# Attention and feed-forward on one core: scores paired with maxima of the other rows, three places for probabilities, v weighed in one block

## What was changed

The two sides of a maxima pair and of a score pair are no longer issued together: each score is issued next to a maxima matmul of the other half of TensorE's rows. v is weighed in one block of 512 queries, for the step s - 2 instead of s - 1, and stands between side 1 and side 0 of the maxima of `k` = 0. `pr` has places for three steps, the copy of the sums of a unit is made one step later, and a copy of the setup on ScalarE is made earlier.

```diff
--- before.py
+++ after.py
@@ -161,7 +161,7 @@
         qx = sb("qx", [P, NG, 2, QH], FP32R)
         kx = sb("kx", [P, NG, 2, N], FP32R)
         vst = sb("vst", [P, 2, KT, NG, HG, VW])
-        pr = sb("pr", [P, 4, 2, QH])
+        pr = sb("pr", [P, 6, 2, QH])
         mx = sb("mx", [P, 2, 2, 2 * QT, 2])
         negm = sb("negm", [P, 32])
         mt = sb("mt", [P, 32])
@@ -653,6 +653,8 @@
                 act.wait_ge(part2_ready if n == 1 else part1_ready, parts_of(1))
                 act.dma_start(q_dram[0, 0, :, :, n].rearrange("g s e j t -> (e j) (g s) t"),
                               qkp[:, 0, n % 2, 0:QH].bitcast(FP32)).then_inc(q_stored[0], 16)
+            act.wait_ge(setup_mm, 2)
+            nc.scalar.copy(dn_y[:, 1, :], ps[:, 4, :]).then_inc(setup_copied, 1)
             act.wait_ge(q_stored[0], QST)
             for side in range(2):
                 for rep in range(PARTS):
@@ -666,8 +668,6 @@
                 nc.scalar.copy(kx[rows, 1:NG, :, :].rearrange("p g j t -> p g (j t)"),
                                kx[rows, 0:1, :, :].rearrange("p g j t -> p g (j t)").bitcast(FP32)
                                .to_broadcast([ROWS - PROD, NG - 1, 2 * N])).then_inc(ones_copied, 1)
-            act.wait_ge(setup_mm, 2)
-            nc.scalar.copy(dn_y[:, 1, :], ps[:, 4, :]).then_inc(setup_copied, 1)
 
             def read_piece(n):
                 (kind, half), b = PIECES_OF_BATCH[n % NPIECES], n // NPIECES + 1
@@ -706,11 +706,11 @@
             for s in range(TOTAL):
                 for n in range(HG):
                     act.wait_ge(exp_scores, HG * s + n + 1)
-                    if n == 0 and s > 1:
-                        act.wait_ge(pv_done, s - 1)
-                    nc.scalar.activation(pr[:, 2 * (s % 2) + n // 2, n % 2, :],
+                    if n == 0 and s > 2:
+                        act.wait_ge(pv_done, s - 2)
+                    nc.scalar.activation(pr[:, 2 * (s % 3) + n // 2, n % 2, :],
                                          ps[:, SCORE_BANKS[scores.place("s", s, n)], :], ACT.Exp).then_inc(exp_done, 1)
-                    if n == 1 and s % STEPS == 0 and s > 0:
+                    if n == 1 and s % STEPS == 1 and s > 1:
                         copy_o(s // STEPS - 1)
                 if piece_at(s + LEAD) is not None:
                     read_piece(piece_at(s + LEAD))
@@ -1032,54 +1032,49 @@
                     by, count = before
                     pe.wait_ge({"max": max_read, "exp": exp_done, "piece": piece_read}[by], count)
 
-            def max_pair(c, k):
+            def max_side(c, k, side):
                 u, r = c // STEPS, c % STEPS
                 g, j, t = u % NG, r // QT, r % QT
-                if c == STEPS and k == 0:
-                    pe.wait_ge(ones_copied, 2)
-                    pe.wait_ge(zeros_ready, 4)
-                if r == 0 and k == 0:
-                    pe.wait_ge(q_loaded[g], LOAD * (u // NG + 1))
-                    if u // NG % 2 == 0:
-                        pe.wait_ge(k_loaded[g], LOAD * (u // (2 * NG) + 1))
-                place_read(maxima.before("max", c, k))
+                if side == 1:
+                    if c == STEPS and k == 0:
+                        pe.wait_ge(ones_copied, 2)
+                        pe.wait_ge(zeros_ready, 4)
+                    if r == 0 and k == 0:
+                        pe.wait_ge(q_loaded[g], LOAD * (u // NG + 1))
+                        if u // NG % 2 == 0:
+                            pe.wait_ge(k_loaded[g], LOAD * (u // (2 * NG) + 1))
+                    place_read(maxima.before("max", c, k))
                 banks = ps[:, MAX_BANKS[maxima.place("max", c, k)], :]
-                for side in range(2):
-                    nc.tensor.matmul(banks[:, side, :], side_rows(qx, SROWS, side)[:, g, j, t * P:(t + 1) * P],
-                                     side_rows(kx, SROWS, side)[:, g, j, k * 512:(k + 1) * 512],
-                                     start=True, stop=True).then_inc(max_scores, 1)
-
-            def score_pair(s, j):
+                nc.tensor.matmul(banks[:, side, :], side_rows(qx, SROWS, side)[:, g, j, t * P:(t + 1) * P],
+                                 side_rows(kx, SROWS, side)[:, g, j, k * 512:(k + 1) * 512],
+                                 start=True, stop=True).then_inc(max_scores, 1)
+
+            def score(s, n):
                 u, kt = s // STEPS, s % STEPS
-                g = u % NG
-                if kt == 0 and j == 0:
+                g, j, side = u % NG, n // 2, n % 2
+                if kt == 0 and n == 0:
                     pe.wait_ge(m_loaded[u % 2], MLOAD * (u // 2 + 1))
-                for side in range(2):
-                    place_read(scores.before("s", s, 2 * j + side))
-                for side in range(2):
-                    nc.tensor.matmul(ps[:, SCORE_BANKS[scores.place("s", s, 2 * j + side)], :],
-                                     side_rows(kx, ROWS, side)[:, g, j, kt * P:(kt + 1) * P],
-                                     side_rows(qx, ROWS, side)[:, g, j, :],
-                                     start=True, stop=True).then_inc(exp_scores, 1)
-
-            def weigh_v(s, part):
+                place_read(scores.before("s", s, n))
+                nc.tensor.matmul(ps[:, SCORE_BANKS[scores.place("s", s, n)], :],
+                                 side_rows(kx, ROWS, side)[:, g, j, kt * P:(kt + 1) * P],
+                                 side_rows(qx, ROWS, side)[:, g, j, :],
+                                 start=True, stop=True).then_inc(exp_scores, 1)
+
+            def weigh_v(s):
                 u, kt = s // STEPS, s % STEPS
                 b, g = u // (2 * NG), u % NG
-                if kt == 0 and part == 1:
+                if s < 0:
                     return
-                t = slice(0, QH) if kt == 0 else slice(part * QH // 2, (part + 1) * QH // 2)
-                if part == 0:
-                    pe.wait_ge(exp_done, HG * (s + 1))
+                pe.wait_ge(exp_done, HG * (s + 1))
                 if kt == 0:
                     pe.wait_ge(o_bank_free, u + 1)
                     if s % BATCH == 0 and s > 0:
                         pe.wait_ge(piece_split, splits_before(piece_of("v", b, 1) + 1))
                 for h in range(HG):
-                    last = nc.tensor.matmul(ps[32 * h:32 * h + VW, 5, t], vst[:, b % 2, kt, g, h, :],
-                                            pr[:, 2 * (s % 2) + h // 2, h % 2, t],
-                                            start=(kt == 0), stop=(kt == STEPS - 1 and part == 1))
-                if kt == 0 or part == 1:
-                    last.then_inc(pv_done, 1)
+                    last = nc.tensor.matmul(ps[32 * h:32 * h + VW, 5, :], vst[:, b % 2, kt, g, h, :],
+                                            pr[:, 2 * (s % 3) + h // 2, h % 2, :],
+                                            start=(kt == 0), stop=(kt == STEPS - 1))
+                last.then_inc(pv_done, 1)
 
             def make_piece(n):
                 (kind, half), b = PIECES_OF_BATCH[n % NPIECES], n // NPIECES + 1
@@ -1160,29 +1155,29 @@
                     project_out(n // 3 - 1)
 
             for c in range(LEAD):
-                max_pair(c, 0)
-                max_pair(c, 1)
+                for k in range(2):
+                    for side in (1, 0):
+                        max_side(c, k, side)
                 if piece_at(c) is not None:
                     make_piece(piece_at(c))
             for s in range(TOTAL):
-                if s + LEAD < TOTAL:
-                    max_pair(s + LEAD, 0)
-                score_pair(s, 0)
-                if s > 0:
-                    weigh_v(s - 1, 0)
-                if s + LEAD < TOTAL:
-                    max_pair(s + LEAD, 1)
-                score_pair(s, 1)
-                if s > 0:
-                    weigh_v(s - 1, 1)
+                for j in range(2):
+                    score(s, 2 * j)
+                    if s + LEAD < TOTAL:
+                        max_side(s + LEAD, j, 1)
+                    if j == 0:
+                        weigh_v(s - 2)
+                    if s + LEAD < TOTAL:
+                        max_side(s + LEAD, j, 0)
+                    score(s, 2 * j + 1)
                 if s == TOTAL - 1:
                     project_out(2)
                     transpose_x1(0)
                 if piece_at(s + LEAD) is not None:
                     make_piece(piece_at(s + LEAD))
                 beside_attention(s - (TOTAL - 11))
-            weigh_v(TOTAL - 1, 0)
-            weigh_v(TOTAL - 1, 1)
+            weigh_v(TOTAL - 2)
+            weigh_v(TOTAL - 1)
 
             pe.wait_ge(exp_done, HG * TOTAL)
 
```

## The program it belongs to

```
B, N, E = 4, 1024, 128; H = 16; d = 8
qkv = layernorm(x) @ W_qkv + b_qkv          # q, k, v: (B, N, H, d)
energy = einsum('bqhe,bkhe->bqhk', q, k)
attn = softmax(energy, axis=-1) / sqrt(E)
out = einsum('bihv,bvhd->bihd', attn, v).reshape(B, N, E)
x = x + layernorm(out @ W_out + b_out)
x = x + layernorm(feed_forward(layernorm(x)))
```

## Baseline

| | before |
|---|---|
| time, median of 3 runs | 867.04 us (866.89 to 867.27) |
| the profiled execution | 866.02 us, span 864.2 us |
| TensorE (PE) matmuls busy | 771.4 us, 89% |
| VectorE (DVE) busy | 709.0 us, 82% |
| ScalarE (ACT) busy | 655.2 us, 76% |
| GpSimd (POOL) busy | 259.7 us, 30% |
| granted TensorE clock, 100 to 770 us | 1.00 |
| chain that ended last | PE 83%, ACT 8%, issue 4%, DVE 4% |
| row maxima, VectorE (L840) | 512 reduces, mean 1224 ns; idle before them 91.2 us |
| exponentials, ScalarE (L711) | 1024, mean 595 ns; idle before them 95.3 us |

### Profiler output for the unedited kernel

The page is one execution under the profiler, slowest core; times in us unless marked ns, Lnnn a source line. Parts: engine busy times, 40 slices in busy tenths (PEclk is TensorE's granted clock), DMA queues, the critical chain, the costliest instruction groups (busy, mean ns, idle before and its releaser), DMA issues.

```text
span 864.2 us, 17436 instructions
## 1 busy us (share of the span) xinstructions
PE 771.4 (89%) x6564; PEld 344.6 (40%) x6564; DVE 709.0 (82%) x954; ACT 655.2 (76%) x1201; POOL 259.7 (30%) x327
## 2 busy tenths in 40 slices
PE   4178999999999999999999999999999999899995
PEld 2033333333333343333333433333333333346874
DVE  6487899999998878999998789999999999456672
ACT  2504888888888878888888888888888888777674
POOL 5512433633333458443301210000000000023664
PEclk9557999999999999999999999999999999999999
DMA  7921111163231102453300002422200001010101
GB/s 195 157 61 35 37 43 44 43 189 67 44 67 44 44 20 91 138 138 86 52 23 15 13 13 69 115 44 43 44 19 19 20 19 34 8 39 31 46 25 49
DMA packets 35540, 49.33 MB, mean 57 GB/s; under 512 B 13955, under 2 KB 23428, under 8 KB 34438
## 3 DMA queue, kind: packets, MB, share of 16 engines
q1 hardware_dynamic: 31074, 37.07, 18.4%
q0 software_dynamic: 2592, 9.44, 3.3%
q10 hardware_dynamic: 1796, 1.76, 0.8%
HBM read 32.25 MB, written 15.99 MB: 56 GB/s over the span
## 4 chain that ended last, share of the span: by engine, by line
PE 83%; ACT 8%; issue 4%; DVE 4%; POOL 1%; DMA 1%; ACTq 0%; POOLq 0%; DVEq 0%
PE ps L1078 32%; PE ps L1048 22%; PE ps L1060 18%; ACT pr L711 5%; PE ps L1203 3%; PE ps L1197 2%; DVE mx L840 2%; PE ps L1099 2%; ACT kx L666 1%; PE ps L1004 1%; PE ps L1140 1%; PE ps L1009 1%; DMA q_parts<-qkp 1%; PE ps L1127 1%; POOL rs L593 0%
## 5 line engine op out<-in xcount | busy, mean ns | idle before, releaser
L840 DVE TENSOR_REDUCE mx<-ps 128x2 f32<-128x1024 f32 x512 | 622.3, 1224 | 91.2 <-PE ps L1048 80.9
L711 ACT ACTIVATE pr<-ps 128x512 f32<-128x512 f32 x1024 | 556.5, 595 | 95.3 <-PE ps L1060 94.5
L1078 PE MATMUL ps<-pr,vst 128*9 128x256 f32 (+1 forms) x3840 | 311.6, 396 | 0.0
L1048 PE MATMUL ps<-kx,qx 62*128 62x512 f32 x1024 | 259.2, 505 | 28.1 <-ACT dn_y L670 19.0
L1060 PE MATMUL ps<-qx,kx 64*128 64x512 f32 x1024 | 225.2, 424 | 44.8 <-ACT pr L711 44.7
L1048 PEld LDWEIGHTS ps<-kx,qx 62*128 62x128 f32 x1024 | 98.0, 189 | 253.9 <-issue 206.0
L1060 PEld LDWEIGHTS ps<-qx,kx 64*128 64x128 f32 x1024 | 109.2, 184 | 95.0 <-ACT pr L711 73.8
L551 POOL CAST mparts<-mt 128x32 fp32r<-128x32 f32 x32 | 6.7, 211 | 415.9 <-DVE mt L855 415.9
L1078 PEld LDWEIGHTS ps<-pr,vst 128*9 128x9 f32 x3840 | 57.0, 88 | 118.5 <-issue 62.3
L692 ACT COPY osb<-ps 128x512 f32<-128x512 f32 x32 | 18.8, 586 | 24.4 <-PE ps L1078 24.4
L1203 PE MATMUL ps<-wdn,wst 128*128 128x128 f32 x256 | 32.6, 278 | 0.8 <-ACT wst L729 0.8
(11 more groups left out here) (102 smaller groups left out, 393.9 us busy)
## 6 DMA issues: line engine op xcount, KB each, us to landing
kx<-k_parts SPq DMA_DIRECT2D x64, 128.0 KB, 4.3
qx<-q_parts SPq DMA_DIRECT2D x124, 64.0 KB, 3.1
q_parts<-qkp SPq DMA_DIRECT2D x21, 256.0 KB, 5.4
wst<-L_ffn_up_weights POOLq DMA_DIRECT2D x9, 512.0 KB, 4.3
wst<-L_ffn_down_weights POOLq DMA_DIRECT2D x9, 512.0 KB, 4.1
k_parts<-qkp SPq DMA_DIRECT2D x8, 512.0 KB, 4.9
o_sums<-osb SPq DMA_DIRECT2D x128, 18.0 KB
o_in<-o_sums SPq DMA_DIRECT2D x16, 144.0 KB
```

What stands on the lines that cost most here:

```text
L711: nc.scalar.activation(pr[:, 2 * (s % 2) + n // 2, n % 2, :], ps[:, SCORE_BANKS[scores.place("s", s, n)], :], ACT.Exp).then_inc(exp_done, 1)
L840: nc.vector.tensor_reduce(mx[:, c // STEPS % 2, :, c % STEPS, k], ps[:, MAX_BANKS[maxima.place("max", c, k)], :], AX.X, ALU.max).then_inc( ...
L1048: nc.tensor.matmul(banks[:, side, :], side_rows(qx, SROWS, side)[:, g, j, t * P:(t + 1) * P], side_rows(kx, SROWS, side)[:, g, j, k * 512: ...
L1078: last = nc.tensor.matmul(ps[32 * h:32 * h + VW, 5, t], vst[:, b % 2, kt, g, h, :], pr[:, 2 * (s % 2) + h // 2, h % 2, t], start=(kt == 0) ...
```

## A guess before measuring

A closed cycle through one maxima place was to bound each step, its terms summing to 3.24 us, taken as 3.2; 243 steps give 778 us in place of 669, 109 us more, so 975 us, range 930 to 1000.

## Measured

The kernel now needs 13.5% more time.

| | before | after |
|---|---|---|
| time, median of 4 runs | 867.01 us (866.89 to 867.27) | 983.51 us (983.25 to 984.22) |
| span of the profiled execution | 864.2 us | 981.5 us |
| ratio after / before | | 1.1345 (95% interval 1.1325 to 1.1364) |

The account below looks back on a forecast made before the run.

Parts of the forecast that it names:

- the reduce 1.22: VectorE's reduce of one maxima place, half of 2.36 us with its overlap: 1.22 us of the cycle per step.
- the signal 0.14: Signal to TensorE after the reduce ends, taken to be as from ScalarE: 0.14 us of the cycle.
- the first side 0.34: On TensorE, the first maxima side until the next matmul: 0.34 us of the cycle.
- the block 0.97: On TensorE, weighing v for 512 queries between the two maxima sides: 0.97 us of the cycle.
- the second side 0.57: From the start of the second maxima side to the start of the next reduce: 0.57 us of the cycle.
- a side alone might give way sooner: Reason for taking the cycle's sum of 3.24 us as about 3.2 us per step.
- 243 steps at 3.2 us: Stretch from the 27th reduce to the last: 778 us in place of 669, so 109 us more.
- The projections of the next batches: Claimed to fit beneath the cycle of the maxima place, as the copy and TensorE's and ScalarE's own work do.
- within a microsecond or two: Claim that the lead before the 243 steps and the tail after them stay within this much.
- The once-per-unit wait of 1.55 us: VectorE's wait behind the copy of the sums, once per eight steps; the change was to take it away.
- one weighing block per step: TensorE had two blocks weighing v in each step; the change was to take one away.
- the case that VectorE alone sets the step: Sides and weighing overlap, cycle falls below two reduces, 31 waits of 1.55 us go: about 819 us; faster had chance 0.05.

## Afterwards

### Why the prediction was right

**The main cause.** The weighing of v stands between the two matmuls that fill one place of maxima scores, so refilling that place takes a whole block longer, and the place can't be reduced meanwhile. With two places and two uses per step, the place of the first half of the keys is always the same one. In the trace of the changed kernel a step is the reduce and its signal 1.28 us (403.28 to 404.56), the first side until the block 0.42, the block 0.98 and the second side until the next reduce 0.54: 3.22 us, against 2.68 us before (21.46 us per unit of eight). Moving the block behind both sides, and nothing else, took the kernel from 983.5 to 844.3 us. Shortening each reduce by 0.53 us (half of the keys left out, one run each) took 119 us from the changed kernel, to 864.3 us, and only 7 us from the old one, to 860.8, which shows that the reduce is on the closed loop in the one and not in the other.

**The terms of the sum.** The prediction added the reduce 1.22, the signal 0.14, the first side 0.34, the block 0.97 and the second side 0.57, in all 3.24, and took 3.2 us for it, since a side alone might give way sooner. The steps came at 3.22. The signal from VectorE was shorter than the one from ScalarE that stood in for it (0.04 against 0.14), and the first side lasted longer, 0.42 us. The gap of 0.34 had been read from a pair followed by a pair, with no wait ahead of it. Here the side has waited for its place, runs alone, and a block follows. Which of these makes the difference no run separates; that it runs alone is not needed for it, as in the kernel before a pair of scores that had waited (408.88 us) was also followed by the block after 0.43 us (409.31). The two errors nearly cancelled, which was luck, and the reason for rounding down was wrong: a side alone gave way later, not sooner. With 3.24 the same count would have given 787 us for the steps and about 985 us in all.

**The count and the total.** 243 steps at 3.2 us were to take 778 us; they took 791. Nearly 6 us of the difference are the 0.024 us per step (25.79 / 8 = 3.224). The rest are units that the count had not set apart. The projections of the next batches, which the prediction said would fit beneath the cycle, add 6.5 us: a unit with them takes 26.71 or 27.67 us against 25.79. Their chain is not that of the maxima place:

```profile
350.34 0.60 ACT pr L711
...
350.99 1.16 PE ps L1004 x8
352.14 0.43 PE ps L1058
352.57 0.98 PE ps L1074 x8
```

A projection (L1004) is written into a score place, so it waits for an exponential, and the next step's scores and block stand behind it: from block to block 3.71 us (348.79 to 352.50), 0.49 more than in a step without one. The first three steps took 2.1 us longer than three others; the granted clock was 0.50 there, from 71 to 79 us. And the last reduce ended 0.8 us before a further step would have begun. In the other direction, the attention began 2.4 us earlier and the part behind the last maxima was 2.1 us shorter, where the prediction said within a microsecond or two. So 975 us was forecast and 983.5 measured.

**What became of the gains.** The once-per-unit wait of 1.55 us for the copy of the sums did go, and so did one weighing block per step, which by the traces saves TensorE about 0.12 us (two blocks of 0.55 for one of 0.98), but both lay within time that the new cycle leaves idle. With the block moved behind both sides something of them appears: 844.3 us, 0.972 of the old time (0.9689 to 0.9752), a unit 20.79 us in place of 21.46. Which of the changes gives how much of this no run separates. It is also 25 us above the 819 us that the prediction gave for the case that VectorE alone sets the step. VectorE doesn't: back to back its reduces start 1.13 us apart, 2.26 us for two, and the 1.23 us that the prediction took for nearly full was the pace at which TensorE fed it. The next limit is the three score places, with TensorE's own work close beneath. The third score must be exponentiated before the second score of the next step can be written (1.18 us), then 0.42 us until the block and 0.98 us for it, 2.58 us per step.

**Which part does what.** With the pairing undone and the block behind both pairs the kernel took 892.7 us, 48 us more than with the pairing: there the maxima pair is inside the loop of the score places, and the step is 2.82 us. So the pairing helps a block of 512 (without it the kernel is 26 us slower than the kernel before), and neither the pairing nor the block's size makes the loss, as both are kept in the run of 844.3 us; the position of the block between the sides does. A third place for the maxima scores, which would be another way to break the loop, was not tried. With only half of the weighing left between the sides (the other half behind the second score) the kernel took 902.6 us; this fits the same account, but TensorE alone needed 2.78 us in most of its steps there, so the run doesn't measure the cycle by itself.

The Trainium skill says in "Perfetto Trace Analysis", section Optimization Strategy, that the same gap repeating on an engine that should be saturated can mean that there isn't enough SBUF or PSUM for the next tile. The trace agrees in part: VectorE idles 0.86 us in nearly every step for want of a filled place. But the number of places was the same in the kernel of 867 us and in that of 844 us; what had grown was the time to fill one.

The Trainium skill says in "TensorEngine Tiling (Array Packing)", section Key Properties, that different tiles of the array can load weights and multiply in parallel. The trace agrees where both are ready: the second side and a score on the other rows start together at 402.74 us. It also shows the limit of relying on it: where one of the two waits for its place (401.34 us) it runs alone.

### What to carry to other kernels

For every buffer that goes round between two engines, add up fill, signal, read and signal, with all that the program order puts between the first and the last write; multiplied by how often that place is used per step (here once: two places, two uses) it is a floor for the step, whatever the busy shares say. When work is put between two writes into the same place, it is added to that loop in full, even if the engine has to do it anyway: here 0.98 us, which lifted the loop above the old limit and the step from 2.68 to 3.22 us. And when one loop is broken, compute the next one before naming a gain: here the score places held at 2.58 us what two reduces, 2.26 us back to back, would have allowed to be shorter.

### What the runs showed of the hardware

After TensorE had waited 3.4 us for a transfer near the end of the kernel with the block moved, its granted clock was lower for the following microseconds. Busy time and granted clock by stretch in that run (columns: stretch in us; TensorE, weight loads, VectorE, ScalarE, GpSimd busy; granted clock; share of the DMA engines; GB/s):

```profile
700.00:712.00 12.00, 10.67 (x68) 3.82 (x64) 10.97 (x12) 9.35 (x18) 0.46 (x2) 1.00 0.14 50
712.00:720.00 8.00, 5.96 (x28) 2.20 (x28) 2.96 (x3) 3.16 (x6) 0.00 (x0) 0.57 0.01 2
```

A mean of 0.57 of 2.4 GHz, so mostly the lower level of 1.2 GHz: from 714 to 718 us it was 0.50. A score matmul took 0.79 us there in place of 0.50, and the unit 25.13 us in place of 20.79. The short waits in the kernel after had no such effect: between 100 and 800 us its TensorE was busy 89.1% of the time, and its clock stayed at 1.00.
